# A transformer block on eight cores: a new order of the attention unit, of the beginning and of the FFN

### What is the reference?

```python
xn = _layernorm(x)
# attention
proj = xn @ W_in.T + b_in                      # q, k, v
q, k = _rope(q, sin, cos), _rope(k, sin, cos)
att = jnp.einsum('bhqd,bhkd->bhqk', q, k) * scale
att = softmax(where(tril, att, -inf))
y = jnp.einsum('bhqk,bhkd->bhqd', att, v)
attention = y @ W_out.T + b_out
# ffn: x_prev is xn shifted by one token
xr = mu_r * xn + (1.0 - mu_r) * x_prev
xk = mu_k * xn + (1.0 - mu_k) * x_prev
ffn = sigmoid(xr @ W_r.T) * (square(relu(xk @ W_k.T)) @ W_v.T)
```

### Which lines change?

Each unit's P.V is gathered into four visits (steps 0; 1 and 2; 3 to 5; 6 to 8; and 9 to 11 together with step 0 of the next unit), and the adds of the P tiles are events of their own. Each P tile of a unit has a place of its own, 6,400 columns in all, in which LayerNorm's output, the rope of one projection and the bias lie at other times. The two pairs of banks `g_ps` and `m_ps` become one ring of four that all jobs pass in order. The maxima of rows 0 to 511 (near) and 512 to 1023 (far) are transposed and stored apart, and four of the far ones are made in the unit itself. The second score product reads the same tile `q_sb` as the first. The beginning loads x in quarters, starts with 22 matmuls on zeros (`warm`), has the near operands laid out apart from the far ones, and ends after the near maxima of unit 0; its 16 far maxima lie in unit 0. All four FFN quarters lie in units 6 and 7 of 0 to 7, with the sigmoid made of Exp and Ln instead of Tanh, on tiles lent by others.

```diff
-P_BUFS = 4
+RING = 4
+P_AT = {}
+P_COLS = 0
+for _n, (_half, _j, _h) in enumerate(TILES):
+    if _j > 0:
+        P_AT[_n] = P_COLS
+        P_COLS += HALF - first_column(_n)
...
 def slot(u):
...
-        pv = [("pv", dict(n=n, u=u)) for n in (2 * s - 2, 2 * s - 1)] if s else []
...
+    if u > 0:
+        for s in range(2):
+            at[s, "b"] += maxima(u, len(CHUNKS) - LATE + s * LATE // 2, LATE // 2)
+        at[2, "a"] += far_row(u)
...
+        at[1, "b"] += visit(prev, 9, 10, 11) + visit(u, 0) + acc(prev, 9, 10, 11) + acc(u, 1)
+        at[3, "b"] += row_sums(1, prev)
...
+    at[3, "b"] += visit(u, 1, 2) + acc(u, 2, 3)
+    at[6, "b"] += visit(u, 3, 4, 5) + acc(u, 5, 6)
+    at[9, "b"] += row_sums(0, u) + visit(u, 6, 7, 8) + acc(u, 7, 8)
...
+    for f, first in enumerate((2, 7, 12, 16)):
+        for kind, behind, place in (("ffs", 0, "a"), ("ffs", 0, "b"), ("ffx", 1, "b"), ("ffk", 2, "b"), ("ffr", 2, "c"),
+                                    ("ffe", 3, "c"), ("ffd", 4, "b"), ("ffg", 5, "a"), ("ffv", 5, "c")):
+            s = first + behind - STEPS * (u - NP + 2)
...
 def beginning():
+    ev = [("xload", dict(q=q)) for q in range(4)] + [("first_loads", {})]
+    ev += [("stats", dict(q=0)), ("stats", dict(q=1)), ("ln", dict(half=0))]
+    ev += [("stats", dict(q=2)), ("stats", dict(q=3)), ("whi", dict(u=0)), ("wlo", dict(u=0)), ("warm", dict(k=18))]
+    ev += [("xt", dict(half=0, c=c)) for c in range(CK)]
+    ev += [("ln", dict(half=1)), ("wvhi", dict(u=0)), ("wvlo", dict(u=0)), ("warm", dict(k=4))]
+    ev += project(0, 0, 0) + project(0, 1, 0) + turn(0, 0)
+    ev += [("xt", dict(half=1, c=c)) for c in range(CK)]
+    ev += values(0, 0) + hi(0, 0) + [("near_operands", {})] + values(1, 0) + lo(0, 0)
+    ev += [("near_rest", {}), ("whi", dict(u=1)), ("wlo", dict(u=1)), ("wload", dict(u=2)), ("wvload", dict(u=2))]
+    ev += project(1, 0, 0) + project(1, 1, 0) + turn(1, 0) + project(0, 0, 1) + project(0, 1, 1) + hi(1, 0) + turn(0, 1) + lo(1, 0)
+    ev += [("far_operands", {})] + maxima(0, 0, 8) + values(2, 0) + [("mt", dict(far=0, u=0))] + values(3, 0)
+    ev += project(1, 0, 1) + project(1, 1, 1) + turn(1, 1) + [("spread", {}), ("bo", {})]
...
+            e.bank = before["g_ready"] % RING
+            e.bank_freed = readers[-RING] if len(readers) >= RING else None
...
             def do_qk(e):
-                    act.wait_ge(pv_done, at_least(e.pv_free))
-                    act.wait_ge(acc_done, at_least(e.acc_taken))
+                        act.wait_ge(S["pv_done"], len(TILES) * (e.u - 1) + e.n + 1)
+                        act.wait_ge(S["acc_done"], added_through(e.u - 1, e.n))
```

More of the change, by code:

```diff
@@ L57, in after @@
         return self.counted_with[name]
[L60 to L71, removed]
-def slot(u):
[L76 to L105, removed]
-    ev = []
[L107 to L112, removed]
-    for s in range(STEPS):
-        qk = [("qk", dict(n=n, u=u)) for n in (2 * s, 2 * s + 1)]
-        pv = [("pv", dict(n=n, u=u)) for n in (2 * s - 2, 2 * s - 1)] if s else []
[L117 to L129, removed]
-    return ev
@@ new lines, in qk, with acc, visit, maxima @@
+def qk(u, s):
+    return [("qk", dict(n=n, u=u)) for n in (2 * s, 2 * s + 1)]
+def acc(u, *steps):
+    return [("acc", dict(n=n, u=u)) for s in steps for n in (2 * s, 2 * s + 1)]
+def visit(u, *steps):
+    return [("pv", dict(n=n, u=u)) for s in steps for n in (2 * s, 2 * s + 1)]
+def maxima(u, first, count):
+    return [("max", dict(idx=i, u=u)) for i in range(first, first + count)]
+def row_sums(half, u):
+    return [("sum", dict(half=half, u=u)), ("norm", dict(half=half, u=u))]
+def project(half, part, u):
+    return [("proj", dict(half=half, part=part, u=u))]
@@ new lines, in turn, with split, far_row, values @@
+def turn(half, u):
+    return [("rope", dict(half=half, u=u)), ("radd", dict(half=half, u=u))]
+def split(half, u):
+    return [("hi", dict(half=half, u=u)), ("lo", dict(half=half, u=u))]
+def far_row(u):
+    return [("mt", dict(far=1, u=u))]
+def values(k, u):
+    return [("vproj", dict(k=k, u=u))]
+def out_project(k, u):
+    return [("oproj", dict(k=k, u=u))]
+def value_jobs(u):
+    pair = u - u % 2 + 2
+    if pair >= NP or pair == 2:
+        return [[], []]
+    return [values(2 * (u % 2) + k, pair) for k in range(2)]
@@ new lines, in ffn @@
+def ffn(f, *kinds):
+    return [(kind, dict(f=f)) for kind in kinds]
+def slot(u):
+    at = {(s, place): [] for s in range(STEPS) for place in "abc"}
+    prev, nxt, after, third = u - 1, u + 1, u + 2, u + 3
+    v_first, v_second = value_jobs(u)
+    if nxt < NP and nxt > 1:
+        at[0, "a"] += [("operands", dict(u=nxt, part=0))]
+    if u > 0:
+        for s in range(2):
+            at[s, "b"] += maxima(u, len(CHUNKS) - LATE + s * LATE // 2, LATE // 2)
+        at[2, "a"] += far_row(u)
+        if nxt < NP:
+            at[2, "a"] += [("operands", dict(u=nxt, part=1)), ("operands_rest", dict(u=nxt))]
+        at[0, "b"] += out_project(0, prev)
+        at[1, "b"] += visit(prev, 9, 10, 11) + visit(u, 0) + acc(prev, 9, 10, 11) + acc(u, 1)
+        at[3, "b"] += row_sums(1, prev)
+        at[2, "b"] += out_project(1, prev)
+        at[5, "a"] += out_project(2, prev)
+        at[7, "a"] += out_project(3, prev)
+    else:
+        at[1, "b"] += visit(u, 0) + acc(u, 1)
+    at[0, "b"] += v_first
+    at[8, "b"] += v_second
+    at[3, "b"] += visit(u, 1, 2) + acc(u, 2, 3)
+    at[6, "b"] += visit(u, 3, 4, 5) + acc(u, 5, 6)
+    at[9, "b"] += row_sums(0, u) + visit(u, 6, 7, 8) + acc(u, 7, 8)
+    if after < NP:
+        at[2, "a" if u else "c"] += project(0, 0, after)
+        at[3, "a"] += project(0, 1, after) + turn(0, after)
+        at[6, "c"] += split(0, after)
+        at[7, "b"] += project(1, 0, after)
+        at[8, "a"] += project(1, 1, after) + turn(1, after)
+        at[10, "c"] += split(1, after)
+    if third < NP:
+        at[9, "a"] += [("wload", dict(u=third))]
+        at[11, "c"] += [("whi", dict(u=third)), ("wlo", dict(u=third))]
+    if u % 2 and third < NP:
+        at[3, "c"] += [("wvload", dict(u=third))]
+        at[10, "c"] += [("wvhi", dict(u=third)), ("wvlo", dict(u=third))]
+    if u == 0:
+        at[0, "c"] += [("wvhi", dict(u=2)), ("wvlo", dict(u=2)), ("whi", dict(u=2)), ("wlo", dict(u=2))]
+        at[1, "c"] += split(0, 1)
+        at[2, "c"] += split(1, 1)
+        for s, first, count in ((0, 8, 5), (1, 13, 5), (2, 18, 6)):
+            at[s, "a"] += maxima(0, first, count // 2)
+            at[s, "b"] += maxima(0, first + count // 2, count - count // 2)
+        for s in range(4):
+            at[s + 2, "c"] += values(s, 2)
+        at[3, "a"] = far_row(0) + at[3, "a"]
+        at[3, "c"] += [("operands", dict(u=1, part=h)) for h in range(2)] + [("operands_rest", dict(u=1))]
+    if nxt < NP:
+        counts = (0, 0, 0, 0, 3, 3, 2, 2, 1, 3, 3, 3) if u else (0, 0, 0, 0, 0, 0, 3, 4, 1, 4, 4, 4)
+        done = 0
+        for s, count in enumerate(counts):
+            mine = maxima(nxt, done, count)
+            at[s, "a"] += mine[:count // 2]
+            at[s, "b"] += mine[count // 2:]
+            if done < len(NEAR) <= done + count:
+                at[s + 1, "a"] += [("mt", dict(far=0, u=nxt))]
+            done += count
+    if u == 0:
+        at[4, "c"] += [("xb", {})]
+    if u == NP - 3:
+        at[11, "c"] += [("ffw", {})]
+    if u == NP - 2:
+        for f, s in enumerate((0, 4, 8, 11)):
+            at[s, "a"] += ffn(f, "xsum")
+    for f, first in enumerate((2, 7, 12, 16)):
+        for kind, behind, place in (("ffs", 0, "a"), ("ffs", 0, "b"), ("ffx", 1, "b"), ("ffk", 2, "b"), ("ffr", 2, "c"),
+                                    ("ffe", 3, "c"), ("ffd", 4, "b"), ("ffg", 5, "a"), ("ffv", 5, "c")):
+            s = first + behind - STEPS * (u - NP + 2)
+            if 0 <= s < STEPS:
+                at[s, place] += [(kind, dict(f=f, part=int(kind == "ffs" and place == "b")))]
+    if u == NP - 1:
+        at[10, "c"] += out_project(0, u) + out_project(1, u) + [("store", dict(k=k)) for k in range(2)]
+    ev = []
+    for s in range(STEPS):
+        first, second = qk(u, s)
+        ev += [first] + at[s, "a"] + [second] + at[s, "b"] + at[s, "c"]
+    return ev
@@ L169, in program_order, with ending @@
+def ending():
+    u = NP - 1
+    return visit(u, 9, 10, 11) + acc(u, 9, 10, 11) + row_sums(1, u) + \
+        [e for k in (2, 3) for e in out_project(k, u) + [("store", dict(k=k))]]
 def program_order():
@@ L173, in program_order, with by_scalar @@
         ev += slot(u)
[L174 to L184, removed]
+    return ev + ending()
+Q_DMAS = 8
+LO_DMAS = 4
+RING_KINDS = ("xt", "proj", "vproj", "sum", "oproj", "max", "mt", "bo", "ffk", "ffr", "ffv")
+def by_scalar(f):
+    return f["u"] == 1 and f["half"] == 0
 def signals(kind, f):
-    s = {"g_ready": 1} if kind in G_JOBS else {}
+    s = {"g_ready": 1} if kind in RING_KINDS else {}
     if kind == "qk":
[L191 to L194, removed]
```

(169 more changed lines are left out.)

783 lines of the change are left out of this document (406 added, 377 removed).

### Where does the old version spend its time?

One profiled execution on the slowest core, in us unless ns is written; L12 is line 12 of the kernel. 1 busy time (PEld: TensorE's weight loads), 2 busy tenths in 40 slices (PEclk: granted clock), 3 DMA queues, 4 the chain that ended last, 5 costly groups with the idle time before them and its releaser, 6 DMA issues.

```text
span 439.1 us, 5983 instructions; the slowest of 8 cores (433.2 to 439.1 us)
## 1 busy us (share of the span) xinstructions
PE 374.6 (85%) x1672; PEld 232.1 (53%) x1672; DVE 241.2 (55%) x534; ACT 164.1 (37%) x317; POOL 258.9 (59%) x352
## 2 busy tenths in 40 slices
PE   1288467799979997899899979998999989989975
PEld 1168345576446644664566446645675646644442
DVE  5466278317744775277737752777477745551121
ACT  1413220243334333532353335333645363534411
POOL 4022900237785678457855785578567866665680
PEclk9998877899999999999999999999999999998996
DMA  7700940093009500840085008400830084000011
GB/s 205 215 25 4 233 100 0 14 210 90 1 18 206 114 1 3 194 118 0 10 194 134 2 0 199 114 1 19 188 86 0 0 188 102 1 2 1 0 49 48
DMA packets 17776, 33.89 MB, mean 77 GB/s; under 512 B 4176, under 2 KB 11344, under 8 KB 17744
## 3 DMA queue, kind: packets, MB, share of 16 engines
q1 hardware_dynamic: 17360, 32.47, 30.8%
q0 software_dynamic: 384, 1.05, 1.1%
HBM read 7.22 MB, written 1.05 MB: 19 GB/s over the span
## 4 chain that ended last, share of the span: by engine, by line
PE 48%; POOL 18%; issue 14%; DVE 6%; SPq 5%; ACT 4%; DMA 3%; POOLq 1%; ACTq 0%; DVEq 0%
POOL acc L893 13%; PE y_ps L523 9%; PE g_ps L452 7%; PE m_ps L483 6%; PE st_ps L507 6%; PE st_ps L508 5%; PE g_ps L542 4%; PE g_ps L531 4%; PE g_ps L466 4%; POOL p_sb L878 3%; SPq L937 2%; ACT p_sb L654 2%; POOL rope L869 2%; DMA w_raw<-wqk 1%; PE g_ps L559 1%
## 5 line engine op out<-in xcount | busy, mean ns | idle before, releaser
L893 POOL TENSOR_TENSOR acc<-acc,p_sb 128x512 f32<-128x512 f32 (+3 forms) x160 | 160.0, 1023 | 31.1 <-PE y_ps L523 24.4
L654 ACT ACTIVATE p_sb<-st_ps 128x512 f32<-128x512 f32 (+3 forms) x160 | 71.0, 468 | 151.1 <-POOL acc L893 80.6
L483 PE MATMUL m_ps<-k,q 128*128 128x512 f32 (+1 forms) x192 | 81.4, 439 | 17.1 <-DVE row_max L807 9.9
L803 DVE CUSTOM_DVE_ANT_0 masked<-m_ps,mask_b 128x128 bf16<-128x128 f32 (+3 forms) x128 | 61.3, 487 | 44.5 <-PE m_ps L483 44.5
L507 PE MATMUL st_ps<-q,k 128*128 128x512 f32 (+1 forms) x192 | 70.4, 371 | 9.3 <-ACT p_sb L654 4.3
L483 PEld LDWEIGHTS m_ps<-k,q 128*128 128x128 f32 x192 | 36.9, 193 | 73.9 <-issue 28.8
L523 PE MATMUL y_ps<-p_sb,v 128*64 128x512 f32 (+3 forms) x320 | 68.2, 488 | 7.8 <-ACT p_sb L654 5.1
L508 PE MATMUL st_ps<-q,k 65*128 65x512 f32 (+1 forms) x192 | 66.1, 349 | 0.0
L878 POOL TENSOR_SCALAR_AFFINE_SELECT p_sb<-p_sb 128x128 f32<-128x128 f32 x112 | 35.8, 325 | 43.3 <-ACT p_sb L654 42.6
L807 DVE TENSOR_REDUCE row_max<-m_ps 128x1 f32<-128x512 f32 x64 | 44.0, 688 | 24.1 <-PE m_ps L483 23.0
L507 PEld LDWEIGHTS st_ps<-q,k 128*128 128x128 f32 x192 | 36.3, 189 | 35.3 <-issue 16.1
(11 more groups left out here) (81 smaller groups left out, 486.1 us busy)
## 6 DMA issues: line engine op xcount, KB each, us to landing
q<-parts SPq DMA_DIRECT2D x92, 128.0 KB, 2.4
k<-parts SPq DMA_DIRECT2D x92, 128.0 KB, 2.4
w_raw<-wqk SPq DMA_DIRECT2D x8, 256.0 KB, 3.8
out_acc<-x SPq DMA_DIRECT2D x2, 512.0 KB, 5.3
wo_sb<-wo SPq DMA_DIRECT2D x1, 1024.0 KB, 10.6
wv_raw<-wv SPq DMA_DIRECT2D x4, 256.0 KB, 4.8
out<-out_acc SPq DMA_DIRECT2D x4, 256.0 KB, 2.2
cos_sb<-cos_t SPq DMA_DIRECT2D x1, 512.0 KB, 7.6
```

Source lines behind the costliest of these rows:

```text
L483: mm(m[:, 0:width], q1[s][:, h, P * t:P * t + P], k1[s][:, h, lo:lo + width], start=True, stop=True)\
L654: A(probs(e), st_ps[e.n % 2][:, c0:HALF], ACT.Exp, scale=SCALE).then_inc(exp_done, 1)
L803: ins = nc.vector.tensor_tensor_reduce(out=masked[:, e.idx % 2, 0:width], in0=m_ps[e.idx % 2][:, 0:width], in1=mask_b[:, HALF - width:HALF ...
L893: tt(a, a, probs(e), ALU.add).then_inc(acc_done, 1)
```

### What were the times without the change?

| | before |
|---|---|
| time, median of three runs | 438.79 us |
| the profiled execution: its span | 439.1 us, the slowest of 8 cores (433.2 to 439.1) |
| TensorE busy | 374.6 us (85%) |
| GpSimd busy | 258.9 us (59%) |
| VectorE busy | 241.2 us (55%) |
| ScalarE busy | 164.1 us (37%) |
| granted clock, by core | 0.957 to 0.969 |

### What was expected?

The prediction took TensorE to bound the stages where the change acts. Its sum was 438.8 - 41 + 14 - 21 - 2 = 388.8 us, about 391 with 3 given back; it took 389, range 368 to 410.

### Did it help?

The kernel now needs 6.5% less time.

| | before | after |
|---|---|---|
| time, median | 438.79 us | 409.74 us (409.05 to 411.44) |
| ratio | | 0.9348, 95% interval 0.9313 to 0.9383 |
| the profiled execution: slowest of 8 cores | 439.1 us (433.2 to 439.1) | 407.0 us (398.7 to 407.0) |
| TensorE busy | 374.6 us | 358.4 us |
| first exponential of unit 0, core 6 | 90.9 us | 49.6 us |

The kernel is 29 us faster. In some executions the cores of one half of the chip run at a lower clock and take longer, as cores 0 to 3 did in the profiled one of the changed kernel (medians 405.7 us at 0.947, against 399.7 us at 0.961 on cores 4 to 7); the ratios are taken without such executions.

What follows compares the result with a forecast made beforehand.

Steps and rivals of the forecast that it cites:

- the gain of 41 us ahead of the units: Beginning: the first exponential starts at 50 us in place of 90.7, 41 us earlier.
- the work that comes back inside: Inside the units: two FFN quarters cost 10.4 us and the far maxima about 3.5, together 14 us.
- the ring's wait: In a unit: a place for each P tile removes the wait, saving 2 of the 3.75 idle us.
- the switches: In a unit: four visits in place of twelve P.V pairs save 1.5 us of TensorE's busy time.
- 3 us for each of seven units: Units: 2 us of idle and 1.5 us of busy time, taken as 3 us a unit, save 21 us.
- VectorE's lumps: All units: one ring of banks passes VectorE's lumps to TensorE and bunched adds delay masks, losing 3 us.
- way to a slower kernel: TensorE behind VectorE and bunched adds, 6 us a unit, beginning gains only 10: about 449 us; slower by over 2%, chance 0.03.

### Why was the prediction off?

**The sign and the start.** The forecast was 389 us, between 368 and 410 (its own sum, with 3 us given back, makes 391.8). The result is 409.7 us, and the ratio of 0.9348 makes it 410.2, at the range's upper edge or just past it: faster, but by 29 us in place of 50. The first exponential was expected at 50 us, and it starts at 49.6 us on core 6, so the gain of 41 us ahead of the units was right. The step that failed is the work that comes back inside, put at 14 us: some 22 us came back with two FFN quarters and 11 us in unit 0. That is 19 of the 21 us missed. Two other misses, more gained in units 1 to 5 and more lost on the slowest core, partly cancel, and that is luck.

**The main cause of the gain is the visits.** With P.V and its adds put back one step behind their tiles, and all else of the change kept, the kernel took 445.2 us, as slow as before (ratio 1.0066). With the wait of a four-place ring added it took 434.8 us, 1.4% under the kernel before, and with the low part of q and k made by GpSimd, in place of the ring's wait, 438.5 us; with the visits it takes 409.7 us. So the visits, with the places for P tiles that they need, are worth about 25 us, and all else, the early start included, about 6. The visits alone make 19 us of it on the core where VectorE was held least (418.6 us by steps with the places, 399.2 in visits). It is TensorE's own time that went: on the slowest cores 381.3 us busy of 432.4 by steps with the ring, and 358.4 of 407.0 us in visits, 23 of the 25 us.

The prediction had the switches at 1.5 us a unit, "an estimate that no row prices", and 2 us a unit for the ring's wait, which it rounded down to 3 together. P.V's 384 products on core 6 were busy for 85.1 us in the kernel before and 69.9 us after, 1.9 us a unit, and TensorE as a whole gained 2.9 us a unit against steps with the ring (23 / 8). On core 6 a unit took 44.9 us with steps and ring, 43.1 us with steps and places, and 39.1 us with visits and places: the ring was worth 1.8 us, close to the forecast, the visits 4, which was too low in the forecast.

**The units.** The step "3 us for each of seven units" failed both ways. Units 1 to 5 gained 28 us on core 6 (220.8 to 192.8 us), 5.6 us each, of which 0.3 is a FFN quarter that left unit 5 (it cost 1.7 us there, by the kernel before without the FFN). Per unit TensorE's idle time fell by 1.6 us and its busy time by 4.0. The last two gained nothing: with the FFN left out of both kernels, units 6 and 7 took 34.2 and 44.0 us after and 34.1 and 42.8 us before. With no projections, and in unit 7 no maxima, to fill it, TensorE waits there for others (busy about 34 of 44 us in unit 7), and the last visit's adds stand bunched in front of the last row sums, for which TensorE waits 3.5 us in place of 2.0. That those waits are why the saved busy time brought nothing is read from the traces and wasn't tried.

**The work that came back.** The sum had 14 us of it: 10.4 for two FFN quarters and 3.5 for the maxima. The first term was mis-sized. Without the FFN the changed kernel took 380.7 us, so four quarters in units 6 and 7 cost 29 us, 7.2 us each and not 5.2. Without it the kernel before took 425.4 us, so there they cost 15 us, of which on core 2 the two in the beginning cost 9 and the two in the units and the end 7. In the units the FFN thus costs some 22 us more than before, where the sum had 10.4; 9 us of the early start are the other side of it, so that the move lost 14 us in all. TensorE waits for the quarter's mixing, as in unit 6 of core 4 (timeline: start us, us):

```profile
307.11 2.25 POOL L1037 TENSOR_TENSOR acc_sb<-acc_sb,p_sb 128x256 f32<-128x256 f32 x4
...
307.56 4.49 DVE L933 SCALAR_TENSOR_TENSOR v<-rope,omu_sb,v 128x255 f32<-128x255 f32 x4
...
312.19 3.29 PE L649 MATMUL g_ps<-v,cos_sb 128*128 128x256 f32 x8 [3.23 <-DVE v L933]
```

Four mixings that take 1.67 us together at 363 us take 4.49 us beside GpSimd's adds; TensorE idles for 3.2 us, and the eight products behind it take 3.29 us in place of 1.89, at a granted clock of 0.58 of 2.4 GHz from 312 to 316 us, that is mostly at the 1.2 GHz level. The idle time and the slower products here are 4.6 us of the 8 that four quarters cost above the 21 us of TensorE's time in the sum; the rest stays open.

**Unit 0.** The start was right and still 11 of its 41 us came back in unit 0 (40.7 to 52.0 us on core 6). The prediction gave that unit 3.5 us more. TensorE is busy there for 5.7 us more (43.3 against 37.5) and idle for 5.3 us more (8.7 against 3.5). It holds all four V projections for the next pair (before: two) beside the maxima, and unit 1's maxima start only once its operands are laid out. On core 4 TensorE waited (the waits of 50 to 102 us: in total, times, longest):

```profile
PE g_ps L590 <- DVE near_max L914: 3.0, 1, 3.0
PE g_ps L590 <- DMA k<-parts: 2.9, 2, 1.9
PE g_ps L590 <- DVE far_low L918: 1.2, 1, 1.2
PE g_ps L598 <- DVE near_max L914: 1.1, 1, 1.1
```

The clock was 0.83 from 50 to 70 us and 0.95 from 70 to 102 us on that core. Putting the 16 far maxima back into the beginning moved the first exponential 7.9 us later in the mean of the cores and unit 1's by only 0.8 us: the far maxima's share of the early start was hardly a gain. What held unit 1 back beyond these waits wasn't tried.

TensorE's longest wait of the changed kernel stands right before unit 0: 5.8 us on core 6, until 48.4 us, for the copy of the row of maxima. That row was ready at 35.7 us, but its DMA went out at 45.9 us, behind sixteen copies of operands in SyncE's queue at about 0.6 us each. Whether an earlier copy would have gained anything wasn't tried.

**Given back to VectorE's lumps.** The prediction set 3 us for one ring of banks and bunched adds. Its way to a slower kernel named the danger in them, TensorE behind VectorE, and it exists: the subtraction that makes the low part takes 1.2 us alone and at most 2.0 us in the kernel before, on every core. With P.V by steps and the places its longest was 4.9 to 6.6 us on seven cores. In the changed kernel it was (min/median/max ns) on core 6, then on core 0:

```profile
L882 DVE TENSOR_TENSOR parts<-rope,parts x15: 1212/1331/2134, 19.3 to 293.8; 128x1024 fp32r<-128x1024 f32 x15
```

```profile
L882 DVE TENSOR_TENSOR parts<-rope,parts x15: 1215/1335/4840, 20.0 to 299.0; 128x1024 fp32r<-128x1024 f32 x15
```

These cores ended at 399.2 and 406.8 us. Core 0 also had the lower clock (0.946 against 0.963), so the trace doesn't separate the two causes. The metric takes the slowest core: it fell by 29 us where core 6 fell by 37 (435.9 to 399.2).

### What carries over to other kernels?

Where TensorE is full, count its switches between full and 64-column products: gathering P.V into four visits a unit, with places for its tiles, saved about 25 us, while all the rest, with a start 41 us earlier, saved about 6, as most of that start came back as work and waits in later stages. Ask of every start moved forward which stage holds the next one, and of work moved into a full stage what its feeding engines wait for there; in a unit in which TensorE waits, fewer busy microseconds brought nothing here. Adds gathered in long rows on GpSimd need a gap wherever VectorE reads two SBUF tensors. And a total that lands on a forecast doesn't show its mechanism: cut the trace by stage first.

### What did the runs show of the hardware?

VectorE can be shut out for a whole row of GpSimd instructions, not just for one. With P.V by steps, one subtraction lasted 6.64 us in place of 1.2, through ten back-to-back instructions of GpSimd, and ended 1.1 us after the last. The Trainium skill, page "SBUF — State Buffer", section "SBUF: two separate sides", says that the two engines share a port pair under an exclusive lock held for a whole instruction, when VectorE has two SBUF inputs and GpSimd reads SBUF. The trace agrees, and adds that the instructions of GpSimd followed one another while VectorE stood waiting.

A wait more can make a kernel faster: the ring's wait on top of P.V by steps took 445.2 us to 434.8 us and the spread of the cores from 19 to 5 us, though on the core with the shortest holds each unit got 1.8 us longer. With it the longest subtraction took 1.70 us.

Stretches of TensorE at the 1.2 GHz level mostly went with long waits. On core 4 of the changed kernel there are six. Five begin during or soon after an idle time of 3.0 to 5.3 us, such as the wait of 3.2 us above; before the sixth, at 60.1 us, TensorE had idled for only 1.2 us.
